# A transformer layer on eight cores: a new order for the start, the last attention head and the last residual sums

### Which function is being tuned?

```python
# x: (4, 2048, 2048) float32; 16 heads of 128; hidden 5632
def attn(x):
    q, k, v = proj(q_w), proj(k_w), proj(v_w)       # (4, 16, 2048, 128)
    scores = einsum('bhqd,bhkd->bhqk', q, k) / sqrt(128)
    scores = where(tril, scores, -1e30)             # causal
    av = einsum('bhqk,bhkd->bhqd', softmax(scores), v)
    out = av * sigmoid(einsum('bhqd,ed->bhqe', q, gate_w) + gate_b)
    return einsum('bsd,ed->bse', merge_heads(out), o_w)

def ffn(x):
    g = einsum('th,ih->ti', x, gate_w) * gate_s
    u = einsum('th,ih->ti', x, up_w) * up_s
    return einsum('ti,hi->th', silu(g) * u, down_w) * down_s

x = x + layernorm(attn(layernorm(x)))
x = x + layernorm(ffn(layernorm(x)))
```

### What was edited?

The rules of the order change in five places. In the prologue the rows x2 and x3 are loaded after V's two weight pieces have landed, the statistics of a later row tile come after the copies of an earlier one, and the pace of the first weight loads shifts. In every head the keys' projection goes ahead of the queries', and the small matmuls of the bound (`sum`) are placed as small jobs. In the last two heads some O-projection matmuls of row tile 1 are fillers (26 for role A, 10 for role B), and the last head uses other banks and another lag. In the O projection the transposes of a row tile come one tile later, between the column groups. At the end of the kernel the down projection is evicted negated, role A has six residual buffers in place of three (one in a part of `ffo` that is free), and the first rows are loaded during the down projection. The program of the odd cores now stands first in the branch.

```diff
@@ class RoleA (9 row tiles, even cores) @@
+    REST, LAST_BANKS, LAST_LAG = 2, (0, 1), 2
+    O_COLS, O_FIRST = (2, 3), (8, 26)
-    PACE = [0, 0, 1, 2, 4, 5, 6, 7]
+    PACE = [0, 0, 2, 3, 4, 5, 6, 7]
-    RES, RES_HDN, RES_FROM = [175104], 2, DC - 2
-    RES_AT = [0, 1, 0, 2, 0, 1, 2, 0, 1]
-    ADDS = [[0], [], [2, 1], [3], [4], [5], [6], [7], [8]]
+    RES = [("ffo",), ("own", 175104), ("hdn", 0, 0), ("hdn", 0, 16),
+           ("hdn", 1, 0), ("hdn", 1, 16)]
+    RES_AT = [0, 1, 2, 3, 1, 4, 5, 2, 3]
+    RES_EARLY = 1
@@ class RoleB (7 row tiles, odd cores) @@
+    REST, LAST_BANKS, LAST_LAG = 4, (0, 1, 6), 3
+    O_COLS, O_FIRST = (3,), (3, 10)
-    PACE = [0, 0, 1, 3, 5, 6, 8, 9]
+    PACE = [0, 0, 2, 4, 6, 7, 8, 9]
-    RES, RES_HDN, RES_FROM = [181248, STG, STG + 8192], 0, 0
+    RES = [("own", 181248), ("own", STG), ("own", STG + 8192)]
     RES_AT = [0, 1, 2, 0, 1, 2, 0]
-    ADDS = [[t] for t in range(7)]
+    RES_EARLY = 3
@@ Order @@
     def bound(self, h):
         self.jobs.append(("bound", h))
+        for i in range(len(self.r.GROUPS)):
+            self.small.append((self.now + 4, "sum", h, i))
         yield 0
+
+    def oproj(self, lo, hi):
+        cols = self.r.O_COLS
+        for n in range(lo, hi):
+            self.jobs.append(("oproj", n // len(cols), cols[n % len(cols)]))
+            yield 512
@@ prologue @@
-        add(("xstat", 2))
-        add(("root", 2))
-        for t in range(r.NK + 1):
-            if t < r.NK:
-                for half in range(2):
-                    self.take(("back", t, half), 2 * (t % 2) + half)
-                add(("back", t))
+        def rows(t):
+            for half in range(2):
+                self.take(("back", t, half), 2 * (t % 2) + half)
+            add(("back", t))
             if t + 2 < r.NK:
-                add(("norm", t + 2))
-                add(("scale", t + 2))
-            if t + 3 < r.NK:
-                add(("xstat", t + 3))
-                add(("root", t + 3))
+                for what in ("xstat", "root", "norm", "scale"):
+                    add((what, t + 2))
             if t == 1:
                 add(("gate_const",))
-            if t == 0:
-                continue
+
+        for t in range(r.NK + 1):
+            if t < 4:
+                rows(t)
...
-            for x in self.vproj(0, t - 1, 1):
-                pass
+            if t > 0:
+                for x in self.vproj(0, t - 1, 1):
+                    pass
+            if 4 <= t < r.NK:
+                rows(t)
@@ fillers: k before q, sums no longer fillers @@
         if 1 < nh < H:
+            for c, (a, n) in enumerate(r.KGROUPS):
+                first.append(self.proj("k", nh, c))
+                cf += KC * 128 * n
             for c, (a, n) in enumerate(r.GROUPS):
                 first.append(self.proj("q", nh, c))
                 cf += KC * 128 * n
-            for c, (a, n) in enumerate(r.KGROUPS):
-                first.append(self.proj("k", nh, c))
-                cf += KC * 128 * n
...
+        if s >= H - 2:
+            lo, hi = (0, r.O_FIRST[0]) if s == H - 2 else r.O_FIRST
+            rest.append(self.oproj(lo, hi))
+            cr += 512 * (hi - lo)
         return first, rest, cf, cr
@@ attention, pop_small @@
-            bank = (0, 1, 6, 7)[gi % 4] if h == H - 1 else gi % 2
-            self.take(("score", gi), bank)
+            banks = r.LAST_BANKS if h == H - 1 else (0, 1)
+            self.take(("score", gi), banks[gi % len(banks)])
...
-                    while len(pending) > (LAG if h < H - 1 else 4):
+                    while len(pending) > (LAG if h < H - 1 else r.LAST_LAG):
...
+                while any(job[1] == "sum" for job in self.small):
+                    self.do_small()
...
-            self.rested = self.now + 2
+            self.rested = self.now + self.r.REST
@@ tensor @@
+            elif op == "oproj":
+                _, kc, c = job
+                T.wait_ge(*self.w_ready(("wo", kc)))
+                T.wait_ge(s.empty[5], fill["turn", o.last_turn[kc]][1])
+                if kc == 0:
+                    T.wait_ge(s.empty[4 + c], self.att_fills[4 + c])
+                mm(self.bank(4 + c)[:, :], self.gat[:, kc, 128:256],
+                   self.wo_buf[kc][:, 512 * c:512 * c + 512], kc == 0, False)
...
-            for kc, c in order:
+            if t == 1:
+                begun = [job[1:] for job in o.jobs if job[0] == "oproj"]
+                order = [x for x in order if x not in begun]
+            for x, (kc, c) in enumerate(order):
+                if t >= 2 and x == KC:
+                    turn_h2(t - 2)
...
-            if t > 0:
-                turn_h2(t - 1)
+        turn_h2(r.NQ - 2)
@@ vector: down projection's eviction and the last sums (ScalarE likewise) @@
-                e.tensor_tensor(
+                e.scalar_tensor_tensor(
                     self.ffo[:, 2 * p:2 * p + nt, dc, :],
...
-                    ALU.mult).then_inc(s.empty[b], 1)
+                    ALU.mult, ALU.mult).then_inc(s.empty[b], 1)
...
+        def add_bottom(t):
+            V.wait_ge(s.y_scaled, t + 1)
+            V.wait_ge(s.y_shift, t + 1)
+            bottom, res = self.half_rows(t, 1)
+            e.scalar_tensor_tensor(bottom, res, k["mv"][t % 4][:, 4:5],
+                                   bottom, ALU.add, ALU.subtract
+                                   ).then_inc(s.y_bottom, 1)
...
+            i, n = self.res_no[t]
+            V.wait_ge(s.res_in[i], 16 * n)
+            top, res = self.half_rows(t, 0)
+            e.scalar_tensor_tensor(top, top, mv[:, 2:3], res, ALU.mult,
+                                   ALU.subtract).then_inc(s.y_added, 1)
+        add_bottom(r.NQ - 1)
@@ sync @@
         for t in range(2, r.NK):
+            if t < 4:
+                Y.wait_ge(*self.w_ready(("v", 0, t - 2)))
@@ gpsimd @@
+        def load_rows(t):
+            i, n = self.res_no[t]
+            G.wait_ge(s.spilled[t % 2], 16 * (t // 2 + 1))
+            if n > 1:
+                was = [u for u in range(t) if r.RES_AT[u] == i][-1]
+                G.wait_ge(s.y_added, was + 1)
+                G.wait_ge(s.y_bottom, was + 1)
+            elif r.RES[i][0] == "hdn":
+                b, n = fill["d7", 2 * r.RES[i][1] + 1]
+                G.wait_ge(s.full[b], n)
+            elif t >= r.RES_EARLY:
+                b, n = fill["d", DC - 2, self.NP - 1]
+                G.wait_ge(s.full[b], n)
+            e.dma_start(self.res[i], d["y"][t].rearrange(
+                "p (a b) -> p a b", b=self.res[i].shape[2])
+                ).then_inc(s.res_in[i], 16)
...
+            if m == 5 * WDS:
+                for t in range(r.RES_EARLY):
+                    load_rows(t)
@@ build_program @@
-        with e.If(role == 0):
+        with e.If(role == 1):
+            run_b(e)
+        with e.Else():
             run_a(e)
-        with e.Else():
-            run_b(e)
```

More of the change, by code:

```diff
@@ L176, in __init__ @@
         self.ds_in = some("ds_in", 2)
-        self.res_in = some("res_in", 3)
+        self.res_in = some("res_in", 6)
         self.y_out = one("y_out")
@@ L381, in fillers @@
                 cf += KC * 128 * n
-            for c, (a, n) in enumerate(r.KGROUPS):
-                first.append(self.proj("k", nh, c))
-                cf += KC * 128 * n
-        sums = []
         if nh < H:
             first.append(self.bound(nh))
-            sums = [self.sums(nh, i) for i in range(len(r.GROUPS))]
-            cr += 128 * r.NQ
         g = s // 2 + 1
@@ L397, in fillers @@
                 cr += KC * 256 * n
-                if sums:
-                    rest.append(sums.pop(0))
-        rest += sums
+        if s >= H - 2:
+            lo, hi = (0, r.O_FIRST[0]) if s == H - 2 else r.O_FIRST
+            rest.append(self.oproj(lo, hi))
+            cr += 512 * (hi - lo)
         return first, rest, cf, cr
@@ L467, in do_small @@
         job = self.small.pop(0)[1:]
-        self.take(job[:3] if job[0] == "gate" else job[:2], 5)
+        self.take(job[:2] if job[0] == "turn" else job[:3], 5)
         if job[0] == "turn":
@@ L562, in memory @@
         rows = sb("hdn_rows", [128, ITN, NT // 2], F32, r.HDN)
[L563 to L569, removed]
+        self.res = []
+        for i, (kind, *at) in enumerate(r.RES):
+            if kind == "own":
+                self.res.append(sb(f"res{i}", [128, 8, 256], F32, at[0]
+                                   )[:, :, :])
+            elif kind == "ffo":
+                self.res.append(self.ffo[:, 1:9, DC - 1, :])
+            else:
+                pair, row = at
+                self.res.append(rows[:, row:row + 16,
+                                     128 * pair:128 * pair + 128])
+        self.res_no, n = {}, [0] * len(r.RES)
         for t, i in enumerate(r.RES_AT):
@@ L572, in memory, with half_rows @@
             self.res_no[t] = (i, n[i])
+    def half_rows(self, t, half):
+        i, n = self.res_no[t]
+        count = self.res[i].shape[1] // 2
```

(51 more changed lines are left out.)

### What does the profiler show before the change?

How to read it: one execution, slowest core, us unless ns; L and a number is a source line. 1 busy time by engine, 2 the same in 40 slices (tenths; PEclk the granted TensorE clock), 3 DMA queues, 4 the chain that set the end, 5 groups by cost and what they waited for, 6 DMA issues and landing times.

```text
span 1676.9 us, 33415 instructions; the slowest of 8 cores (1670.2 to 1676.9 us)
## 1 busy us (share of the span) xinstructions
PE 1592.5 (95%) x12864; PEld 1208.3 (72%) x12864; DVE 848.0 (51%) x1843; ACT 405.0 (24%) x716; POOL 136.7 (8%) x256
## 2 busy tenths in 40 slices
PE   3999999999997899999999999999999999999993
PEld 2666677677675444577777777777777888888883
DVE  5355655555556466575656565656565011111145
ACT  4443333333433222312121212121212000000023
POOL 1000000000001000000000000000001211111110
PEclk9999999999999999999999999999999999999997
DMA  9443334324325443524444444444444554445449
GB/s 250 83 87 63 65 52 72 56 51 77 63 39 102 112 151 132 145 51 76 78 78 80 74 80 80 83 84 77 76 77 70 101 73 72 69 73 71 68 155 312
DMA packets 44402, 153.44 MB, mean 92 GB/s; under 512 B 4880, under 2 KB 5920, under 8 KB 40272
## 3 DMA queue, kind: packets, MB, share of 16 engines
q0 software_dynamic: 36608, 112.42, 38.4%
q1 hardware_dynamic: 7632, 38.80, 6.5%
HBM read 235.09 MB, written 18.87 MB: 151 GB/s over the span
## 4 chain that ended last, share of the span: by engine, by line
PE 88%; DVE 4%; DMA 4%; issue 2%; ACT 1%; DVEq 0%; ACTq 0%; POOLq 0%; SPq 0%
PE psum L695 87%; DMA a_xin<-x_l 2%; PE psum L699 1%; DMA a_hdn_rows<-y_d 1%; DMA a_res<-y_d 1%; DVE a_Bb L1025 1%; DVE psum L1049 1%; DMA cf<-cf_d 1%; DVE st L966 0%; DVE a_ffo L1284 0%; DVE a_gat L1072 0%; DVE a_V L1015 0%; ACT a_ffo L1467 0%; DVE a_ffo L1238 0%; DVE a_ffo L1278 0%
## 5 line engine op out<-in xcount | busy, mean ns | idle before, releaser
L695 PE MATMUL psum<-a_wd,a_hdn 128*128 128x256 bf16 x3168 | 346.2, 273 | 1.2 <-DVE a_hdn L1223 1.1
L695 PEld LDWEIGHTS psum<-a_wd,a_hdn 128*128 128x128 bf16 x3168 | 309.0, 98 | 38.3 <-issue 1.7
L695 PE MATMUL psum<-a_h1T,a_wb 128*128 128x384 bf16 x1536 | 290.5, 328 | 5.4 <-DMA a_wb<-wq_d 3.3
L695 PEld LDWEIGHTS psum<-a_h1T,a_wb 128*128 128x128 bf16 x1536 | 145.8, 98 | 93.7 <-issue 7.9
L695 PE MATMUL psum<-a_h2T,a_ws 128*128 128x288 bf16 x1344 | 178.4, 286 | 0.0
L695 PE MATMUL psum<-a_h2T,a_raw 128*128 128x288 bf16 x1344 | 171.5, 286 | 1.8 <-DVE a_G L1194 1.8
L1383 ACT ACTIVATE a_P<-psum 128x512 bf16<-128x512 f32 x192 | 108.7, 569 | 264.2 <-DVE psum L1049 224.9
L695 PE MATMUL psum<-a_xe,a_raw 128*128 128x288 bf16 x1344 | 171.5, 286 | 0.0
L695 PE MATMUL psum<-a_wb,a_h1T 128*128 128x256 bf16 x1152 | 152.7, 275 | 7.0 <-DMA a_wb<-wv_d 7.0
L1049 DVE TENSOR_TENSOR psum<-psum,a_Bb 128x384 f32<-128x384 f32 (+3 forms) x240 | 115.1, 481 | 86.9 <-PE psum L695 86.2
L695 PEld LDWEIGHTS psum<-a_h2T,a_raw 128*128 128x128 bf16 x1344 | 131.1, 98 | 35.5 <-issue 2.0
(11 more groups left out here) (113 smaller groups left out, 1440.2 us busy)
## 6 DMA issues: line engine op xcount, KB each, us to landing
a_wd<-wd_d POOLq DMA_DIRECT2D x88, 256.0 KB, 4.1
a_raw<-wg_d POOLq DMA_DIRECT2D x42, 512.0 KB, 7.1
a_raw<-wu_d POOLq DMA_DIRECT2D x42, 512.0 KB, 7.0
a_xb<-x_l SPq DMA_DIRECT2D x9, 1024.0 KB, 6.1
y_d<-a_xb SPq DMA_DIRECT2D x9, 1024.0 KB, 3.9
y_d<-a_ffo SPq DMA_DIRECT2D x18, 512.0 KB, 9.9
a_wb<-wv_d POOLq DMA_DIRECT2D x16, 512.0 KB, 9.4
a_wb<-wk_d POOLq DMA_DIRECT2D x16, 512.0 KB, 5.4
```

The source lines that it names most:

```text
L695: return e.matmul(out, lhsT, rhs, start=start, stop=stop, skip_group_check=True)
```

### How long did it take before?

| what | value |
|---|---|
| measured, median of 3 runs | 1679.68 us |
| profiled execution, its own time | 1678.47 us |
| its span on the slowest core (core 6) | 1676.9 us |
| spans of even cores | 1675.8 to 1676.9 us |
| spans of odd cores | 1670.2 to 1672.8 us |
| TensorE busy | 1592.5 us, 95% |
| VectorE, ScalarE busy | 848.0 us (51%), 405.0 us (24%) |
| chain that ended last | TensorE 88%, VectorE 4%, DMA 4% |

### What was expected?

TensorE is busy for 95% of the span, so only its standstills at the start, the last attention head and the tail can give time. Sum: 1679.7 - 12 (tail) - 8 (last head) + 0 (start) = 1660 us, range 1651 to 1668.

### Did it help?

The kernel now needs 1.3% more time.

The changed kernel takes 1701.78 us against 1679.64 us, a ratio of 1.0134 with a 95% interval of 1.0118 to 1.0149: it is slower by 22 us, where 1660 us was forecast. Medians are over all executions, a few of them disturbed (in one experiment 4 of 11, which lifts its median from 1681.2 to 1682.9 us); ratios, spans and means of spans are of undisturbed ones.

The account below looks back on a forecast made before the run.

Parts of the forecast that it names:

- The step that failed: Start: put at 0 for even cores, which set the end by some 5 us; odd cores gain and stay below them.
- The step left out: Small gate and bound reorderings per head touch waits of about 1 us each; nothing was counted for them.
- V's weights: Start: loading V's weights ahead of x2 takes away much of a 7.0 us wait, giving perhaps 5 us.
- The branch: Start: even cores now pay the 5 us difference in first waits, if it comes from which program stands first.
- The last heads: Last head, 520 to 560 us: 26 moved O-projection matmuls fill about 5.5 us of holes, keep the clock up: 8 us less.
- The tail: Kernel's end: six residual buffers let loads run ahead; tail ends at about 1664 instead of 1677, 12 us less; transfer stays.
- The rival that was named: Held x2 and x3 delay the start, jump costs even cores 5 us, tail copies collide: 1686 us; chance of slower 0.03.

Follow-up runs that it names:

- experiment 4: Not a run number: 4 of 11 executions were disturbed. That run: changed kernel with the prologue's whole job order as before; 1682.91 us, 1.0014 times the kernel before.

### Why was the prediction wrong?

**The main cause.** The kernel went from 1679.6 to 1701.8 us because the new order of the jobs in the prologue (all work ahead of the first score) makes the odd cores wait. There TensorE's transposes of a row tile stand right in front of the projection that reads them, from tile 4 on, and the statistics of later tiles come behind the copies. On core 1 this gave 25.4 us of waits for ScalarE's copy in 11 pieces of 1.4 to 4.3 us (1.9 us in 3 pieces before), a granted clock of 0.73 to 0.93 in five stretches of 10 us between 60 and 140 us, and a first score at 153.1 in place of 122.1 us. With the transposes alone put back ahead of V's projection, the first score came at 129.9 us and the kernel took 1685.8 us; with the whole order put back, it came at 120.7 us and the kernel took 1.0014 times as long as the one before, in place of 1.0134. So on core 1 the place of the transposes is worth 23 us at the first score and the later statistics about 9.

**The step that failed: which cores set the end.** The prediction took the start as 0 for the even cores and said that the odd ones "gain and stay below them". It took the new order in the prologue as a matter of which transfer comes first, and asked for every wait only what removes it, never what an instruction that moves will now wait for. The odd cores have 16 row tiles in the prologue, of which 12 have the new place, the even ones 9 and 5; putting the old order back brought the first score 32.4 us forward on core 1 and 4.4 us on core 6. The even cores' start was not 0 either: their first score came 10.1 us later (91.4 to 101.5), of which the order of the jobs is those 4.4 us; the rest is told under the branch.

**The step left out: transposes in the O projection.** The prediction counted nothing for reorderings outside the start, the last head and the tail. The O projection of core 6 took 144.1 us in place of 134.0, with its transposes one tile later. With them alone put back it took 134.2, the stage behind it 3.0 us less, and on core 1 the O projection 105.0 in place of 111.0; the even cores ended at 1667 to 1669 us and the kernel took 1697.5 us, set by the odd cores. The stage was free of TensorE waits before, with 14.7 us for a row tile; now the copy of the transposes stands behind the statistics of the tile before it in VectorE's queue and holds a PSUM bank that a column group of the running tile needs, and the tile takes 16.1 us. The Trainium skill, page "PSUM — Partial Sum Buffer", section "Engine vs sequencer instructions", says that the queues of ScalarE and VectorE are strictly first in, first out. The trace agrees: in the O projection of core 6 the transposes were done at 641.9 us and VectorE's copy began at 645.8, behind the statistics, and in the prologue of core 1 it was 4.3 us from the start of a tile's transposes at 86.3 to the end of their copy at 90.6, of which ScalarE spent 2.1 on the scaling ahead of it.

**V's weights.** A gain of perhaps 5 us was put on loading them ahead of the rows x2 and x3, which removes a wait of 7 us. The wait did vanish; but with the loads let go and paced as before, the wait was back with 7.8 us, the first score of core 1 came only 1.2 us later, that of core 6 no later, and the kernel took 2.8 us more. Holding the rows back moved the wait: with it, the waits for the first normalized rows were 4 us longer on both cores (20.9 against 16.7 us, 26.9 against 22.9).

**The branch.** The cores whose program stands second jump over the other one, since the change the even ones. A cost of 5 us for this was taken from the difference in the first wait, and set off against the gain from V's weights, which did not come on these cores. The sign was right and the size somewhat too small: with their program first again the first score of core 6 came 6.3 us earlier, the even cores ended 8 us earlier on the mean (10 to 12 in the profiled execution), and VectorE's first work there came at 5.0 in place of 13.8 us. The odd cores ended 2.4 us later on the mean. That fits the even cores' late start: with the old order of jobs, but the jump kept, the first score of core 6 was still 5.7 us later than before the change. A kernel with both orders and the branch put back was not run. The Trainium skill, page "Runtime: NRT & Kernel Launch", section "Instruction fetch mechanics", says that a taken branch to a far target makes the sequencer fetch the target's page by DMA before it goes on. The trace agrees: in the first 25 us the DMA queues of kind instruction moved 10 packets, 0.10 MB, on core 6 of the changed kernel, where VectorE stood idle for 13.8 us, and none with its program first. The same holds for core 1 the other way round, with 9 packets in the kernel before and none in the changed one.

**The last heads.** 8 us were expected for the even cores. The whole stretch of heads became 9.3 us shorter on core 6 and 4.8 on core 1: with the moved O-projection matmuls TensorE was busy for 31.9 of the 40 us from 520 to 560 in place of 26.6, and the clock stood at 0.99 in place of 0.76 in the second half. But the 26 matmuls, some 5.6 us, should also have left the O projection, and that stage was not shorter by them: even with its transposes put back it took 134.2 us against 134.0, as TensorE then waited 4.9 us for the first normalized tile. How much of the 9.3 us is due to these fillers and how much to keys ahead of queries was not taken apart.

**The tail.** 12 us less were expected from six residual buffers, and 7.5 came on core 6 (27.2 to 19.7 us behind the last matmul). The chain still ends in a reload into hidden rows, with 20.3 us from its issue to its landing, while the busy share of the DMA engines reads 1.02, at 391 to 409 GB/s. Transfer is what stays, as the prediction said, but more of it than it took: its 17 MB from 1606 us to the end were 19.0 MB in the trace of the kernel before. With all cores ending together, as in the kernel with both orders put back, it was 20.3 us.

**What the rest is worth.** With the prologue's order and the transposes put back and all else kept, the kernel took 1671.6 us against 1679.8, 0.9946 of it (0.9927 to 0.9966). The sum of 1660 would have been 12 us too low even for this kernel.

**The rival that was named.** 1686 us was put on three things: held loads that delay the start, a dearer jump for the even cores, and a collision in the tail. The first cost nothing, the second cost the even cores 8 us, and the tail became shorter. None of them sets the time of 1701.8 us, since the odd cores set it.

### What carries over to other kernels?

When a change moves an instruction in a list that all engines follow, ask what the next instruction of the engine that sets the pace reads or overwrites, and which queue its producer stands in: a transpose and a PSUM copy need some independent matmuls between them and their reader, or the engine stands still for the copy's latency at each tile. Judge it for each kind of core, with its own number of tiles, as a core that was 5 us ahead can come to set the end. And a wait removed at a start that transfers bind can come back at the next one: 7.8 us of it was worth 1.2 us at the first score here.

### What did the runs show of the hardware?

- A tail depends on whether the neighbours are in theirs. With the residual buffers of the change, and the last matmuls of cores 1 and 6 some 30 us apart, the tails took 11.7 and 16.2 us (O projection's transposes put back) and 11.3 and 16.4 (branch put back); with 21 to 23 us between them 13.9 and 19.7 (the changed kernel) and 12.9 and 18.7 (its loads not held); with under 6 us between them 18.4 to 21.5 and 20.3 to 21.1 in three kernels. The end of every tail is transfer, so cores that end together seem to share its rate; no run was made to test that by itself.
- Which of two programs stands first in a branch matters for the core that takes the other one: the first instruction of VectorE on core 6 came at 5.0 or at 13.8 us, on core 1 at 5.1 or 10.3 us (13.9 in the kernel before), and the even cores' spans differed by 8 us on the mean. Of cores 0, 1, 6 and 7, in all eight kernels, only those that jump had packets in the DMA queues of kind instruction in their first 25 us: 9 or 10 of them, 0.09 to 0.10 MB.
- Short holes can cost twice, by themselves and by the clock. On core 1 of the changed kernel the clock granted from 90 to 110 us was 0.83, where TensorE was busy for 7.2 of each 10 us; before the change it was 1.00 from 100 to 110 us, with TensorE busy throughout. Not every such stretch lost it: from 80 to 90 us of the changed kernel TensorE was busy for 6.0 us and the clock was 1.00.

```profile
90.00:100.00 10.00, 7.23 (x64) 6.08 (x64) 5.44 (x14) 5.36 (x7) 0.00 (x0) 0.83 0.00 0
100.00:110.00 10.00, 7.21 (x28) 3.09 (x29) 3.57 (x8) 5.51 (x6) 0.00 (x0) 0.83 0.02 2
```

These are windows of 10 us of core 1 of the changed kernel: length, busy us of TensorE, its weight loads, VectorE, ScalarE and GpSimd, the granted clock, the DMA share and GB/s. 0.83 is a mean over a window between 2.4 GHz and 1.2 GHz.
